# Graph layers on one core: edges that only fill up get rows of their own, and slot tiles load ahead of features

**Trace summary.** How to read it: one execution, slowest core, us unless ns; L and a number is a source line. 1 busy time by engine, 2 the same in 40 slices (tenths; PEclk the granted TensorE clock), 3 DMA queues, 4 the chain that set the end, 5 groups by cost and what they waited for, 6 DMA issues and landing times.

```text
span 4043.0 us, 42919 instructions
## 1 busy us (share of the span) xinstructions
PE 1968.6 (49%) x10767; PEld 1528.2 (38%) x10767; DVE 2549.4 (63%) x5153; ACT 1865.5 (46%) x5179; POOL 2830.5 (70%) x4049
## 2 busy tenths in 40 slices
PE   5719996576666322222100005524545475766663
PEld 2206664455545312222100004413434454665553
DVE  9957775777777489999732215754866456443442
ACT  0018884667667477778310013102212113887773
POOL 8888884888885488888577776666666400877787
PEclk9959997555555555555555557657656666666666
DMA  6667874444544366666422225325334331221220
GB/s 228 232 252 251 266 261 154 138 154 159 158 141 148 104 196 211 206 207 203 118 61 79 67 82 150 91 58 146 101 97 128 113 89 47 70 58 55 61 61 21
DMA packets 261704, 547.95 MB, mean 136 GB/s; under 512 B 107792, under 2 KB 119930, under 8 KB 261462
## 3 DMA queue, kind: packets, MB, share of 16 engines
q1 hardware_dynamic: 179702, 445.68, 33.0%
q0 software_dynamic: 81760, 99.52, 9.9%
HBM read 275.18 MB, written 273.83 MB: 136 GB/s over the span
## 4 chain that ended last, share of the span: by engine, by line
POOL 38%; issue 16%; ACT 11%; PE 10%; DVE 7%; DMA 3%; POOLq 0%; SPq 0%; DVEq 0%; ACTq 0%
POOL arena L1348 19%; POOL result L1343 9%; POOL slot_rows L1343 8%; ACT work L1519 3%; ACT work L1530 3%; PE banks L1879 2%; DMA work<-slot_rows 2%; PE banks L1846 2%; POOL pause L1356 2%; PE banks L1947 1%; ACT arena L1590 1%; PE banks L2027 1%; ACT work L1753 1%; PE banks L1871 1%; ACT work L1762 1%
## 5 line engine op out<-in xcount | busy, mean ns | idle before, releaser
L1343 POOL DMA_INDIRECT result<-work,outi x392 | 474.8, 1211 | 315.4 <-DVE work L1050 193.8
L1343 POOL DMA_INDIRECT slot_rows<-work,dsafe x392 | 396.5, 1011 | 282.1 <-POOL pause L1361 186.1
L1348 POOL DMA_INDIRECT work<-in_x,dsafe x392 | 439.1, 1120 | 112.6 <-POOL pause L1356 104.9
L1348 POOL DMA_INDIRECT arena<-g_by_node_and_edge,m_idx x392 | 433.5, 1106 | 116.1 <-POOL pause L1356 108.2
L1348 POOL DMA_INDIRECT arena<-h_by_node_and_edge,m_idx x392 | 406.0, 1036 | 111.5 <-POOL pause L1356 59.9
L1348 POOL DMA_INDIRECT arena<-input_and_place_by_node,src_i x252 | 302.6, 1201 | 74.9 <-POOL pause L1356 73.0
L1838 PE MATMUL banks<-ident,work 128*128 128x128 f32 x392 | 101.7, 411 | 462.5 <-ACT arena L1501 410.2
L1933 PE MATMUL banks<-ident,work 128*128 128x128 f32 x556 | 123.6, 366 | 388.5 <-DMA work<-slot_rows 277.4
L1530 ACT ACTIVATE work<-work,q_stat 128x64 f32<-128x64 f32 x784 | 264.7, 428 | 1.0 <-DVE q_stat L624 0.9
L1519 ACT ACTIVATE work<-work,q_stat 128x64 f32<-128x64 f32 x784 | 260.2, 338 | 0.0
L1838 PEld LDWEIGHTS banks<-ident,work 128*128 128x128 f32 x392 | 70.2, 217 | 484.9 <-issue 426.9
(11 more groups left out here) (338 smaller groups left out, 6910.3 us busy)
## 6 DMA issues: line engine op xcount, KB each, us to landing
slot_rows<-work SPq DMA_DIRECT2D x64, 834.0 KB
work<-slot_rows SPq DMA_DIRECT2D x139, 384.0 KB, 3.4
input_and_place_by_node<-arena SPq DMA_DIRECT2D x49, 528.0 KB, 3.0
g_by_node_and_edge<-arena SPq DMA_DIRECT2D x49, 512.0 KB
arena<-x_of_destination SPq DMA_DIRECT2D x56, 448.0 KB, 5.1
work<-g_by_node_and_edge SPq DMA_DIRECT2D x49, 512.0 KB, 3.7
h_by_node_and_edge<-work SPq DMA_DIRECT2D x49, 512.0 KB, 2.7
work<-h_by_node_and_edge SPq DMA_DIRECT2D x56, 448.0 KB, 4.0
```

What stands on the lines that cost most here:

```text
L1343: pool.indirect_dma_start(out=table[:, :], out_offset=bass.IndirectOffsetOnAxis(ap=idx, axis=0), in_=of, in_offset=None, bounds_check=boun ...
L1348: pool.indirect_dma_start(out=to, out_offset=None, in_=table[:, :], in_offset=bass.IndirectOffsetOnAxis(ap=idx, axis=0)).then_inc(signal, 16)
```

**Old kernel.**

| | before |
|---|---|
| median of three runs | 4033.5 us |
| profiled execution, its own time | 4044.76 us |
| profiled execution, its span | 4043.0 us |
| GpSimd busy | 2830.5 us (70%) |
| VectorE busy | 2549.4 us (63%) |
| TensorE busy | 1968.6 us (49%) |
| ScalarE busy | 1865.5 us (46%) |
| scatters into slot_rows | 392, from 2047.1 to 3244.1 us |
| loads of slot tiles | 139, from 2415.4 to 3351.8 us |

**Computes.**

```python
edge_index = jnp.stack([src, dst])
h = jnp.maximum(_layernorm(x, axis=-1), 0.0)
x = x + _L0_gnn_ref(h, edge_index, L0_gnn_W1, L0_gnn_b1, L0_gnn_W2, L0_gnn_b2)
h = jnp.maximum(_layernorm(x, axis=-1), 0.0)
x = x + _L1_gnn_ref(h, edge_attr_64, src, dst, edge_type_32, L1_gnn_relation_weight, L1_gnn_res_w1, L1_gnn_res_w2)
...
    # in _L1_gnn_ref, h is nfeat and efeat is edge_attr_64
    h_proj = jnp.einsum('nd,rde->rne', h, relation_weight)
    t_r = h_proj[etype, src]
    h_r = h_proj[etype, dst]
    att = jnp.sum(t_r * jnp.tanh(h_r + efeat), axis=-1)
```

**Patch.** The bound on the scatter into slot_rows goes. The table gets 392 rows behind its slots, one for each column, and an edge that only fills up (its computed place lies far behind the table) gets its column's row there, by a minimum, one more VectorE instruction for each part. The scatters into the other tables keep their bound. In SyncE's program, step s issues the first three slot tile loads of its own step before the features of step s + 2, instead of at the start of the round of step s + 1, behind those features.

```diff
--- before.py
+++ after.py
@@ -124,7 +124,7 @@
         xd_t = nc.dram_tensor("x_of_destination", (EPAD, D), F32).ap()
         a_t = nc.dram_tensor("layer_input_of_destination", (EPAD, D), F32).ap()
         x1d_t = nc.dram_tensor("x1_of_destination", (EPAD, D), F32).ap()
-        slot_t = nc.dram_tensor("slot_rows", (P * KS, RW), F32).ap()
+        slot_t = nc.dram_tensor("slot_rows", (P * KS + KE, RW), F32).ap()
 
         ident = sb("ident", [P, P])
         upper = sb("upper", [P, P])
@@ -788,7 +788,9 @@
                 os.do(ts(lanes_i, pos_i, P - 1, None, ALU.bitwise_and))
                 os.do(ts(pos_i, pos_i, 7, None, ALU.logical_shift_right))
                 os.do(stt(out=slot_row[:, lo:hi], in0=lanes_i, scalar=float(KS), in1=pos_i, op0=ALU.mult, op1=ALU.add))
-                os.did(ts(slot_row[:, lo:hi], slot_row[:, lo:hi], float(t0), None, ALU.add))
+                os.do(ts(slot_row[:, lo:hi], slot_row[:, lo:hi], float(t0), None, ALU.add))
+                os.did(stt(out=slot_row[:, lo:hi], in0=tile_no[:, 0:hi - lo], scalar=float(P * KS + lo), in1=slot_row[:, lo:hi],
+                           op0=ALU.add, op1=ALU.min))
                 at_step[f"slot rows {k}"] = os.n
                 os.did(v.tensor_copy(tile_of[:, lo:hi], pos_i))
                 os.did(v.tensor_copy(relf[:, lo:hi], lanes_i))
@@ -1195,7 +1197,7 @@
                         load(node_block(out, b, lo, hi), qout[lo:hi, b % 2], q_out[b % 2])
 
 
-            lanes = slot_t.rearrange("(l s) w -> l (s w)", l=P)
+            lanes = slot_t[0:P * KS, :].rearrange("(l s) w -> l (s w)", l=P)
             sp.wait_ge(filled, 7)
             for g in range(OWN_EARLY):
                 for k in range(g * ZN // OWN_EARLY, (g + 1) * ZN // OWN_EARLY):
@@ -1285,7 +1287,7 @@
             relations = relw.rearrange("r d e -> d r e")
             load(rel_sb[0:D, :, 0:D], relations, loaded)
             load(rel_sb[D:P, :, D:P], relations, loaded)
-            slots = slot_t.rearrange("(l s) w -> l s w", l=P)
+            slots = slot_t[0:P * KS, :].rearrange("(l s) w -> l s w", l=P)
 
             def load_slots(j):
                 after(sp, rel["z"], j - SB + 1)
@@ -1302,17 +1304,16 @@
                             load_slots(PART_TILE0[k] // RG + j)
 
             for s in range(GE):
-                if s > 0:
-                    load_tiles(s - 1, True)
                 if s + 1 < GE:
                     load_hd(s + 1)
                 if s > 0:
                     load_tiles(s - 1, False)
+                load_tiles(s, True)
                 if s + 2 < GE:
                     load_features(s + 2)
-            for s in (GE - 1, GE):
-                load_tiles(s, True)
-                load_tiles(s, False)
+            load_tiles(GE - 1, False)
+            load_tiles(GE, True)
+            load_tiles(GE, False)
 
 
             def load_f(g):
@@ -1344,6 +1345,10 @@
                                         in_=of, in_offset=None, bounds_check=bound,
                                         oob_is_err=False).then_inc(signal, 16)
 
+            def scatter_all(table, idx, of, signal):
+                pool.indirect_dma_start(out=table[:, :], out_offset=bass.IndirectOffsetOnAxis(ap=idx, axis=0),
+                                        in_=of, in_offset=None).then_inc(signal, 16)
+
             def gather(to, table, idx, signal):
                 pool.indirect_dma_start(out=to, out_offset=None, in_=table[:, :],
                                         in_offset=bass.IndirectOffsetOnAxis(ap=idx, axis=0)).then_inc(signal, 16)
@@ -1356,8 +1361,8 @@
                 pool.memset(pause[:], 0.0).then_inc(consts, 1)
                 pool.wait_ge(consts, next(rests))
 
-            def scatter_slowly(table, idx, of, bound, signal):
-                scatter(table, idx, of, bound, signal)
+            def scatter_slowly(table, idx, of, signal):
+                scatter_all(table, idx, of, signal)
                 pool.memset(pause[:], 0.0).then_inc(consts, 1)
                 pool.wait_ge(consts, next(rests))
 
@@ -1424,8 +1429,8 @@
                 pool.wait_ge(C["hf"], s + 1)
                 for k in range(GT):
                     t = g * GT + k
-                    (scatter_slowly if s > PART_STEPS[1] else scatter)(slot_t, slot_row[:, t:t + 1], perm[:, q, k, :],
-                                                                       P * KS - 1, c_sent[q])
+                    (scatter_slowly if s > PART_STEPS[1] else scatter_all)(slot_t, slot_row[:, t:t + 1], perm[:, q, k, :],
+                                                                           c_sent[q])
 
             for s in range(3):
                 get_neighbours(s)
```

**After the run.** New time over old: 0.9717, so faster.

| | before | changed |
|---|---|---|
| median of four runs | 4033.4 us | 3920.38 us (3915.33 to 3943.69) |
| profiled execution, its own time | 4044.76 us | 3943.69 us |
| profiled execution, its span | 4043.0 us | 3942.0 us |
| ratio of the runs | 1 | 0.9717, 95% interval 0.9672 to 0.9762 |
| idle time before the 392 scatters, ended by the pause behind a scatter | 186.1 us | 66.1 us |

The kernel is 113 us faster, 23 us more than predicted and inside the range. In the profiled executions the spans differ by 101.0 us and the last slot tile loads by 101.5 us, so the whole gain lies ahead of the end of the scoring stage.

The account below looks back on a forecast made before the run. The prediction took GpSimd's issuing of scatters and gathers to bound the kernel where the change acts. Its terms, 100 - 30 + 20 = 90 us saved, gave a forecast of 3943 us, range 3895 to 3995 us.

Parts of the forecast that it names:

- the 0.51 us: Extra idle time before a paused scatter, 0.78 against 0.30 us unpaused, read as the bound's register move exposed behind the pause.
- 14 steps (9 to 22): Of 19 paused steps, those with GpSimd on the path; without the bound each loses 7.1 us, 100 us in all.
- the 30 us to give back: Taken off the 100 us gain for steps that score eleven loads and sort as well, where VectorE's work exceeds 40.4 us.
- the steps after 22: Paused steps outside the about 14 counted with GpSimd on the path; no scatter gain was counted for them.
- 34.4 us a step: VectorE's own work in a mean step of 47.5 us, after its tile waits; said to fit in 40.4 us on average.
- The second edit: Frees a step's first tiles from waiting until GpSimd has sent that step; counted as a gain of 20 us.
- the 23 us in which nothing ran: Idle stretch of 22.99 us at 3155.49 us, most of which freeing a step's first tiles should remove.
- my two reasons: For the 20 us: most of the 22.99 us idle stretch goes, and VectorE keeps up with the faster GpSimd.
- The way to the other side: Scatters back up the DMA queue, features come late: last 19 steps grow 2 us each, 4072 us; slower by over 1%: 0.03.

**Why the prediction was right, and which terms were off.**

**The main cause.** The kernel was bounded, from step 9 of the scoring stage on, by how fast GpSimd issues scatters and gathers. A small memset that GpSimd waits for (a pause) stands between these, and in the trace 238 of the 266 scatters from step 9 on begin right behind the pause of the scatter before: 0.78 us behind it with the bound, 0.28 us without it, which is 14 x 0.5 = 7 us a step. Removing the bound alone brought the ratio to 0.9766 (0.9743 to 0.9788), about 94 of 113 us. A change of the clock doesn't explain it: TensorE's mean granted clock was 0.647 in the profiled execution before and 0.644 in that of the changed kernel. The prediction had this mechanism; the amount that it kept of it, 100 - 30 = 70 us, was too small.

**Its reason.** I read the 0.51 us as the register move for the bound, exposed only behind the pause. That held, in three facts. With the bound kept and the pauses behind scatters removed, the same scatters had 0.30 us of idle time before them, those behind the pause of a gather still 0.82 us, and the kernel took 3933.6 us. With the bound kept and its register written once, the idle time was 0.28 us and the ratio 0.9721, as without bound. And the unpaused scatters of steps 0 to 8 gained nothing in the change, 0.30 us before and after. A bound is not dear here; an instruction between a wait on one's own pause and the next issue is.

**The steps counted.** I counted 14 steps (9 to 22) at 7.1 us, 100 us, and took 30 us back for steps in which VectorE would not keep up. The thirteen intervals from the start of step 9 to that of step 22 went from 616 to 530 us, 86 us less. The idle time that the moves had caused fell there by 96 us, 7.4 us a step, and new waits of GpSimd for the other side gave back 10 us of it, such as 5.4 us in a step that took 44.2 us. With the bound gone but SyncE's order as before, the same intervals lost 76 us, so more was given back while the order still tied the two sides. And GpSimd was on the path for longer than I had it: in the trace of before, steps 22 to 25 still came 46 to 48 us apart, and from step 22 to step 27 another 25 us fell away (21.5 us with the bound alone). So two terms were mis-sized: the 30 us to give back, and the steps after 22, to which I gave nothing for the scatters. Together they are why the forecast of 3943 us was 23 us too high.

The 30 us came from a reading that was off. I had VectorE's own work at 34.4 us a step (34.5 by the rows), which is what was left after its waits for TensorE's tiles. But that counted other idle time as work, one wait of 22.3 us for rows among it. In the twelve steps from the start of step 10 to that of step 22 VectorE was busy for 357.9 us, 29.8 us a step, so it had more room in a step of 40 us than I gave it.

**The second edit.** I counted 20 us for putting a step's first three tile loads ahead of the features. On top of the other edit it gave that (0.9766 to 0.9716, 20 us). By itself it gave 0.9984 (0.9966 to 1.0002): next to nothing, though the 23 us in which nothing ran, from which I had argued, were in the trace of the kernel before. In the trace of the order alone, GpSimd's wait for ScalarE ahead of step 27 was 15.4 instead of 22.3 us, and steps 9 to 27 took 825 instead of 834 us. I read this so: with GpSimd slow, a tile that comes earlier mostly waits longer for the next step. Of my two reasons, the idle time to be removed and a VectorE that keeps up with the faster GpSimd, the second bore the term. It was right in the sum and would have been wrong by itself.

**What took over.** Before, 20.5% of the chain of waits in the stage was in GpSimd's scatters and 7.6% in loads of slot tiles. After the change it is 4.8% and 19.3%. Taking 0.1 us more from each scatter by removing the pauses moved nothing (0.9706 against 0.9717): GpSimd's waits for ScalarE ahead of its scatters grew by 31 us, 46.7 to 77.7. The two sides, GpSimd's steps and the scoring chain's, now lie so close that one edit at a time shows little. What still tied them was SyncE's order: eight of eleven tile loads of a step stood behind features that wait for GpSimd. With scatter pauses gone and TensorE projecting one load's tiles before it turns (transposes) the next one's, putting all of them ahead brought the ratio from 0.9690 to 0.9620, 3890.3 us.

**The way to the other side.** I feared that closer scatters back up in the DMA queue. They didn't: the median issue stayed at 0.98 us, and even without pauses the longest was 2.3 us, against 2.65 us before. Nor did the features come late: in the changed kernel no wait of GpSimd ahead of a scatter ended with a load of features.

Left open: why letting TensorE project one load before it turns the next shortens the end of the stage by 11 to 17 us in the traces while the median stays (3918.2 and 3922.9 against 3920.4 and 3925.4 us), and why the runs of that kernel lie 43 us apart. What goes with it is TensorE's granted clock, 0.61 and 0.63 in steps 9 to 27 against 0.66 to 0.68, and in its slowest runs a mean of 0.634 against 0.648 in its fastest. That the clock is the cause isn't shown.

**What to carry to other kernels.**

Compare the idle time before the same kind of instruction in two surroundings (paused and unpaused, bounded and not). A difference of half a microsecond can be an instruction that the page doesn't count, and on the path it is worth its count times its cost. A run that takes the surroundings away and one that takes the instruction away tell the two apart. Keep a bound for indirect writes in a register that is written once, or give the rows to be skipped a place of their own; both remove the move. When a median doesn't follow its trace, compare the granted clocks of the two kernels, run by run, before looking further. And when two sides feed each other step by step, look in the issuing engine's program for a load that waits for one side and stands ahead of loads that the other side needs: such an edit may measure as nothing until the slower side is eased.

**What the runs showed of the hardware.**

- A register move on GpSimd costs nothing that shows between back-to-back scatters (0.30 us of idle time with and without it) and 0.5 us behind a wait on the engine's own last instruction (0.78 us with it, 0.28 us without).
- Issuing a scatter of 128 rows of 768 bytes takes nearly as long as a gather of 128 rows of 256 bytes: 0.98 against 0.95 us.
- A load of 384 KB issued by SyncE lands after 3.3 us in the median of the changed kernel (3.4 us before). The Trainium skill (DMA: Bandwidth & Descriptors, Anatomy of one DMA — SWDGE (gpsimd) path) gives about 2.0 us plus the bytes by 436e9 for loads issued by GpSimd, by which an estimate is 2.9 us; the trace has somewhat more, and the load was issued by another engine.
- In some kernels the slower runs are those with the lower mean granted clock of TensorE: with TensorE's order swapped, 3905.5 us at a mean of 0.648 and 3948.9 us at 0.634; with all tile loads ahead of the features, 3861.9 us at 0.648 and 3904.9 us at 0.637. Where the runs lie within 5 us of each other this doesn't show (3931.0 us at 0.652, 3936.2 us at 0.657, in the kernel before without scatter pauses), and that the clock is the cause isn't shown.
- The same program had spans of 3942.0, 3932.4 and 3919.1 us in three profiled executions; 13 to 15 us of the difference to the last lie ahead of the first scatter into slot_rows (2059.5, 2061.3 and 2046.6 us). Differences of 10 us between two profiles of this kernel say little without the times of several runs.
